# ScalarE instead of SyncE issues the loads of the weight pieces of a state-space and ternary feed-forward kernel

### What does this kernel compute?

```python
xn = layernorm(x)                                   # x: 4 x 4096 x 1024
out = x + attn(xn) + ffn(xn)

def attn(x):                                        # selective scan, d_inner 2048, 16 states
    xc, res = split(x @ W_in.T + b_in)
    u = silu(causal_conv3(xc) + conv_b)
    dlt, Bm, Cm = split(u @ W_x.T)
    delta = softplus(dlt @ W_dt.T + b_dt)
    dA, dBu = exp(delta * A), delta * Bm * u        # A = -exp(A_log)
    h = scan(dA, dBu)                               # starts anew every 256 tokens
    return (sum_n(h * Cm) * silu(res)) @ W_out.T + b_out

def weight_quant(w):                                # to -1, 0, 1 times one scale per matrix
    s = 1 / clip(mean(abs(w)), 1e-5)
    return clip(round(w * s), -1, 1) / s

def ffn(x):                                         # inner size 4096, activations quantized by row
    gate = silu(act_quant(x) @ weight_quant(w_gate).T)
    up = act_quant(x) @ weight_quant(w_up).T
    return act_quant(gate * up) @ weight_quant(w_down).T
```

### What does the change do?

The block that loads piece at_prep(k) leaves SyncE's program and stands, unchanged in content, at the end of ScalarE's step k, behind the work on the piece of the step before. The same wait stands ahead of the load: that piece p-3, which had the buffer, is done. The stores stay on SyncE.

```diff
@@ SyncE, near the end of step k
-                if at_prep(k) is not None:
-                    p = at_prep(k)
-                    if p >= NWP:
-                        sp.wait_ge(*prepared(p - NWP))
-                    if p < 16:
-                        src = w_outT.ap()[p * 128:(p + 1) * 128, :]
-                    else:
-                        mat, blk, qt = piece(p)
-                        src = w_ffn.ap()[mat, blk, :, qt * 1024:(qt + 1) * 1024]
-                    sp.dma_start(wpf[p % NWP], src).then_inc(wpf_in[p % NWP], 16)
@@ ScalarE, end of step k
+                if at_prep(k) is not None:
+                    p = at_prep(k)
+                    if p >= NWP:
+                        s.wait_ge(*prepared(p - NWP))
+                    if p < 16:
+                        src = w_outT.ap()[p * 128:(p + 1) * 128, :]
+                    else:
+                        mat, blk, qt = piece(p)
+                        src = w_ffn.ap()[mat, blk, :, qt * 1024:(qt + 1) * 1024]
+                    s.dma_start(wpf[p % NWP], src).then_inc(wpf_in[p % NWP], 16)
```

### What did one profiled run look like?

The page is one execution under the profiler, slowest core; times in us unless marked ns, Lnnn a source line. Parts: engine busy times, 40 slices in busy tenths (PEclk is TensorE's granted clock), DMA queues, the critical chain, the costliest instruction groups (busy, mean ns, idle before and its releaser), DMA issues.

```text
span 2586.6 us, 46161 instructions; the slowest of 8 cores (2538.4 to 2586.6 us)
## 1 busy us (share of the span) xinstructions
PE 1922.4 (74%) x11276; PEld 1120.9 (43%) x11276; DVE 1785.0 (69%) x2139; ACT 1815.2 (70%) x3404; POOL 1436.4 (56%) x836
## 2 busy tenths in 40 slices
PE   1246656665466456777989897899888979989898
PEld 1134433443244323445545554555555545544344
DVE  3347999789555566657986688668955888883322
ACT  2269997887787877769877798868865876771111
POOL 0034577557866686546756476646754587672101
PEclk9667867876677668989987899887888879879999
DMA  5957757973688567864346625572367227516764
GB/s 136 277 146 229 212 173 210 263 227 118 201 248 265 151 199 211 243 214 169 125 144 189 210 103 147 174 250 90 99 181 252 83 94 217 183 66 205 258 228 151
DMA packets 331699, 474.93 MB, mean 184 GB/s; under 512 B 19699, under 2 KB 245235, under 8 KB 331381
## 3 DMA queue, kind: packets, MB, share of 16 engines
q1 hardware_dynamic: 331446, 471.97, 59.3%
HBM read 425.69 MB, written 46.20 MB: 182 GB/s over the span
## 4 chain that ended last, share of the span: by engine, by line
PE 39%; ACT 19%; issue 13%; DVE 10%; DMA 9%; POOL 5%; SPq 2%; DVEq 1%; ACTq 0%; POOLq 0%
PE psD L840 14%; ACT dAb L874 9%; PE psD L730 7%; DVE hbuf L1031 5%; PE psY L850 5%; PE psDB L710 4%; PE psD L743 3%; PE psD L771 2%; DMA gu<-w_inT 2%; DMA wring<-s_woutT 2%; POOL hC L1238 2%; PE psD L779 2%; DMA s_w<-guT 2%; ACT L874 1%; DMA wring<-s_winT 1%
## 5 line engine op out<-in xcount | busy, mean ns | idle before, releaser
L1238 POOL TENSOR_TENSOR hC<-hbuf,Cbc 128x1024 bf16<-128x1024 bf16 x512 | 1085.2, 2123 | 754.3 <-DVE hbuf L1031 595.7
L1031 DVE TENSOR_TENSOR_SCAN hbuf<-dAb,psDB 128x512 bf16<-128x512 bf16 x1024 | 1192.4, 1205 | 204.4 <-PE psDB L710 155.9
L874 ACT ACTIVATE dAb<-delta_t,alneg 128x255 bf16<-128x255 bf16 x2048 | 854.8, 494 | 7.1 <-DVE hbuf L1031 4.0
L710 PE MATMUL psDB<-diagB,duT 128*128 128x256 bf16 x2048 | 441.9, 313 | 269.0 <-DVE hbuf L1031 236.9
L840 PE MATMUL psD<-wring,xqf 128*128 128x512 fp8e4 x2048 | 530.2, 411 | 48.7 <-DVE delta_t L1071 20.0
L850 PE MATMUL psY<-hC,eye 128*128 128x256 bf16 x2048 | 370.5, 312 | 45.8 <-DVE gated L1161 45.7
L710 PEld LDWEIGHTS psDB<-diagB,duT 128*128 128x128 bf16 x2048 | 202.0, 108 | 390.2 <-issue 349.2
L840 PEld LDWEIGHTS psD<-wring,xqf 128*128 128x128 bf16 x2048 | 207.4, 103 | 296.0 <-issue 170.4
L850 PEld LDWEIGHTS psY<-hC,eye 128*128 128x128 bf16 x2048 | 221.3, 111 | 157.3 <-issue 99.0
L730 PE MATMUL psD<-wring,guT 128*128 128x512 fp8e4 x1024 | 263.5, 409 | 10.5 <-DVE delta_t L1071 4.6
L771 PE MATMUL psD<-xnsc,wring 128*128 128x258 bf16 x1024 | 170.6, 322 | 98.8 <-DVEq L1088 54.0
(11 more groups left out here) (123 smaller groups left out, 1941.4 us busy)
## 6 DMA issues: line engine op xcount, KB each, us to landing
wring<-s_w SPq DMA_DIRECT2D x256, 512.0 KB, 6.4
guT<-w_ffn SPq DMA_DIRECT2D x192, 512.0 KB, 4.7
wring<-s_woutT SPq DMA_DIRECT2D x128, 512.0 KB, 7.4
wring<-s_winT SPq DMA_DIRECT2D x112, 512.0 KB, 6.8
gu<-w_inT SPq DMA_DIRECT2D x16, 1024.0 KB, 9.8
s_w<-guT SPq DMA_DIRECT2D x96, 128.0 KB, 4.5
xt<-xh SPq DMA_DIRECT2D x16, 512.0 KB, 7.2
s_winT<-wring SPq DMA_DIRECT2D x16, 512.0 KB, 10.6
```

What stands on the lines that cost most here:

```text
L710: mm = t.matmul(psDB[(2 * n + h) % 3][:].rearrange("p (n t) -> p n t", n=2)[:, :, tb * 128:(tb + 1) * 128], duT[Q // 2 % RT][:, (Q % 2 * 2 ...
L874: s.activation(dAb[n % RDA][:, i * CH + 1:(i + 1) * CH], delta_t[Q // 2 % RD][:, Q % 2 * CH + 1:(Q % 2 + 1) * CH], AF.Exp, bias=0.0, scale ...
L1031: v.tensor_tensor_scan(hbuf[k % RH][:, h * 512:(h + 1) * 512], dAb[k % RDA][:, h * 512:(h + 1) * 512], psDB[(2 * k + h) % 3][:], 0.0, ALU. ...
L1238: g_.tensor_tensor(hC[k % RHC][:], hbuf[k % RH][:], Cbc[u % RUN][:], ALU.mult).then_inc(po_mul, 1)
```

### What were the times without the change?

| what | before |
| --- | --- |
| time, median of 2 | 2560.53 us (2557.08 to 2563.98) |
| profiled execution | 2588.12 us |
| its span, slowest core (core 1) | 2586.6 us |
| TensorE matmul, busy | 1922.4 us (74%) |
| ScalarE, busy | 1815.2 us (70%) |
| VectorE, busy | 1785.0 us (69%) |
| GpSimd, busy | 1436.4 us (56%) |
| loads of pieces | 16 of w_outT and 192 of w_ffn, 512 KB each, on SyncE's queue |

### Did it help?

Change in run time: +6.4%.

The kernel became slower: 2733.52 us (median of 11 runs) against 2567.13 us (median of 10 in the same comparisons); ratio 1.0638, 95% interval 1.0604 to 1.0672. The prediction was 2740 us. In some executions the cores of one die ran at a lower granted clock (once 0.76 against 0.84, at 2765.25 us): medians are over all executions, ratios over those without this, so a ratio isn't quite that of the medians.

The account below looks back on a forecast made before the run. The prediction took ScalarE, VectorE and GpSimd together, not the loads, to pace the steps before the change. Late loads add 125 us quantizing, 40 summing and 18 casting: 2560 + 183, about 2740 us, range 2640 to 2850.

Parts of the forecast that it names:

- The loop of the quantizing stretch: While quantizing, load, GpSimd's 1.12 us and ScalarE's 1.15 us close a loop: 6.4 us a step against 5.1, 125 us more.
- two cases: While quantizing, load issued behind ScalarE's last activation (7.0 us a step, 5.9 at best) or during it (1.15 us less).
- the second case: While quantizing, ScalarE's sequencer issues the load while its last activation still runs: 1.15 us less than 7.0 us a step.
- The summing stretch: While summing, every second ScalarE step waits for a load issued one step before: 48 x 0.85 = 40 us more.
- That half: While summing, half of the 1.7 us wait at every second ScalarE step is absorbed, leaving 0.85 us.
- the 3 us of other work: While summing, some 3 us of other work offset a load of about 4.7 us, leaving a 1.7 us wait.
- The casting stretch: While casting, load plus ScalarE's cast, 4.7 + 1.04 = 5.7 us a step against 4.6: 16 x 1.1, about 18 us more.
- That nothing is gained elsewhere: On SyncE, nothing of weight is gained: it still waits for the same pieces ahead of its stores and markers.
- The strongest way to the other side: ScalarE runs ahead, own-queue loads land in 3.6 us, quantizing loop fits 5.1 us: near 2575 us; within 2% chance 0.08.
- The sum: Whole kernel: 2560 us plus 183 us of delay from the quantizing, summing and casting stretches, about 2740 us.

### Why was the prediction right?

**The main cause.** The change gave up the lead of the loads. SyncE could issue the load of a piece as soon as the piece three before it was done; ScalarE issues it only where it has come to the piece just before, one step ahead of use. While quantizing, load, GpSimd's scaling and the next issue then form a closed loop of 5.5 us a round, where steps took 5.1 us on average before and many took less. Over 80 us of that stretch the chain of waits is 81% loads of pieces and 20% that scaling; before, no load of a piece was among its leading lines. Three runs show the cause: with every load still issued by ScalarE but one step earlier, the kernel took 2579.5 us in place of 2733.5; with ScalarE issuing none and SyncE issuing the quantized pieces' loads as late, it took 2750.2 us; and with 208 small extra issues on ScalarE and SyncE loading as before, 2570.0 us, which is not told apart from the 2562.5 us of the kernel before.

**The loop of the quantizing stretch** was forecast at 6.4 us a step against 5.1, for 125 us. It measured 6.17 us on average (586.6 us over 95 distances) against 5.10, for 102 us. The loop was right, the size in part luck. The forecast named two cases, the load issued behind ScalarE's last activation (7.0 us a round) or while it still ran (1.15 us less), and took a value between them. The trace shows the second, 0.08 us after the activation began, and a bare round of 5.5 us. On averages alone the second case would have given only about 72 us (96 times 5.85 less 5.1), too little: the forecast set a loop against a mean step, but the loop is a floor, under which no step can fall, and the steps differ much in length. In the kernel before, the starts of the sign operation on core 5 lie 2.6 to 8.4 us apart, and 60 of the 95 distances were under 5.5 us. In the changed kernel none is under 5.2 us and 53 lie between 5.3 and 5.9. Taken pair by pair, the 60 short ones grew by 93.3 us in all, the 35 others by 8.9.

**The summing stretch** was forecast at 40 us more, with ScalarE waiting at every second piece and half of that absorbed; it was 46.9 us. That half, and the 3 us of other work that were set against a load of 4.7 us, had not been read from the profile, and the mechanism was incomplete: VectorE, which sums the odd pieces, waited for loads too, 78.6 us in 31 waits, against ScalarE's 42.4 us in 23. So this closeness is luck in part. With all loads one step earlier the stretch was 370.5 us, not 405.9; before it was 359.0.

**The casting stretch** was forecast at 18 us more; it was 7.3. The forecast put ScalarE's cast, 1.04 us, into the round in full (5.7 us a step), but here too the load is issued 0.07 or 0.08 us after an activation that had to wait has begun, so that the two overlap; a step took 4.96 us on average (74.4 us over 15 distances). Only 10.6 us of waits came up there.

**That nothing is gained elsewhere** held: SyncE was not freed. Its waits for the pieces to be done, once ahead of the loads and now ahead of the stores and markers, were 657 us before (337.3 + 175.9 + 64.5 + 60.8 + 11.8 + 4.6 + 2.0) and 939 us after (503.9 + 184.9 + 173.4 + 76.9), each on the slowest core.

**The strongest way to the other side**, that the loop fits into the old step of 5.1 us because loads on a queue of their own land in 3.6 us, failed on that number: 3.6 us was the shortest again, the median 4.3 us, and the round 5.5 us.

**The sum** was 183 us of delay; the profile has 162 us at the last sign operation on core 5, and the medians differ by 166 us. That 2740 came so near to 2733.5 is luck as well: the delay was 17 us too large, while the median before came out 7 us above the 2560 us that the sum began with, and 2743 was rounded to 2740.

The Trainium skill, in "DMA: Bandwidth & Descriptors", section "Issuing engines are not separate DMA queues", says that DMAs started by different engines run on the same 16 DMA engines and interleave, and that issuing from several saves only sequencer time. The runs agree as far as they go: with all loads issued by ScalarE one step earlier, the kernel took 0.5% longer than with SyncE's loads (ratio 1.0053, 1.0024 to 1.0082), and nothing was gained by the second issuer. The section "Rules for kernel authors" of the same page advises to issue a DMA early and wait for it late. The runs agree: of 2733.5 us, 154 hung on one step of that (2733.5 less 2579.5).

### What carries over to other kernels?

Before a load is moved to another engine's program, write down what that engine has to finish ahead of the issue, and whether any of that waits for the load before. If so, spare buffers no longer help (the three buffers here were the same in both kernels), and no step can be shorter than the whole round, landing time included. Set that round against each step and not against the mean: here the short steps paid. The landing time doesn't show it (4.7 us before, 4.3 after); the chain of waits does, in which load and consumer then alternate. A load that a compute engine issues is best tried at least one step earlier than the slot that looks natural behind its own work: here that gave back 154 us.

### What did the runs show of the hardware?

- A load issued by ScalarE's sequencer starts beside its running activation: the issue (0.34 us) came 0.08 us after the start of a 1.15 us activation. 208 issues of 2 KB there cost the kernel 0.22%, with an interval that holds zero.
- Issued by SyncE, which here waits by semaphore for the end of the activation, an equally late load made a round of 6.8 us against 5.5 us: the activation's 1.16 us lies in the round, and not beside the load.
- Loads issued earlier landed later (median 5.3 us against 4.3 us) in the faster kernel. Why wasn't measured.
- Behind the pieces, with the same work, the length of the stretch goes with the granted clock of TensorE: in the kernel before it took 1448 us on core 0 at a mean clock of 0.87 and 1413 us on core 5 at 0.95.
